# The early, chunk-wise router and the reordered hand-over of the first stages, in one kernel

## The chip, the cores and the metric

The kernel runs on one core of a Trainium2 chip. The core has TensorE (PE: matrix products and transposes into PSUM; PEld is its loading of weights), VectorE (DVE), ScalarE (ACT), GpSimd (POOL) and SyncE (SP), which issues most of the transfers. Each engine works through its own list of instructions in order, and they wait for each other by semaphores. The metric is the device time of one execution in microseconds.

## The reference, cut to what matters

The input x has 4 batches of 512 rows of 512. Four stages add to it, each on a layer norm of x:

```python
x = x + tanh(g_xattn[0]) * L0_xattn(layernorm(x), fside, ctx)   # stage A: int8-rounded gated expert
x = x + tanh(g_ffn[0])   * L0_ffn(layernorm(x), w_fc, w_proj)   # stage B: ternary weights, squared relu
x = x + tanh(g_xattn[1]) * L1_xattn(layernorm(x), ctx, mask, Wq, Wk, Wv, Wo)   # stage C: 16 heads
x = x + tanh(g_ffn[1])   * L1_ffn(layernorm(x), router_w, norm_w, ...)         # stage D: 2 of 8 experts
```

The router of stage D takes each row of the layer norm, scales it by its root mean square and by norm_w, multiplies by router_w, takes a softmax over 8 experts, keeps the two largest, divides them by their sum, and adds the two experts' outputs with these weights times 4.

## The kernel before, in words

**Tiling.** Rows lie on 128 partitions; a batch is 4 tiles of 128 rows, and x stays in SBUF as x_tok. A product in fp32 is made from an upper half (rounded to the format fp32r) and a lower half (the rest): ScalarE copies the upper half out of PSUM, VectorE subtracts it from PSUM to get the lower one (names with _hi and _lo), and TensorE makes three products, hi times hi, hi times lo and lo times hi (`three`, L1724).

**Stages A and B** run as one loop over batches (`iteration`, one on each engine: L628, L873, L1271, L1779). Step b computes A of batch b and, between its parts, B of batch b - 1 (`hidden` L1730 and `project` L1742, ten of each). The order on each engine is written out by hand. At the end of a step the batches hand over. TensorE ends the products of B for b - 1 and spreads a row of smoothing factors over the partitions (`smooth_rows`, L1662), then turns the normed rows of batch b in four chunks through two PSUM banks (`turn_normed`, L1753), where the third and fourth chunk wait until the lower halves of the first two are out (s_blo). ScalarE copies the factors' row (`evict_row`), makes the normed rows (`normed`, L826) and the upper halves (`turned_hi`). VectorE runs `norm_factors` (L1125), `smooth_x` for batch b + 1 (L1200: multiply, maximum of each row, scale, its inverse), the lower halves (`turned_lo`, L1242), `quantize_x`, `scale_w` (L1214, the weights' maximum and scale), then `add_feed` (L1248: x_tok += B's result of b - 1), and first in the next step `integers_x` (L1210, which writes qx). GpSimd multiplies the weights by the factors (`smoothed`, L601) and rounds them when their scale is there (`rounded`, L609); VectorE makes qw from that (`quantize_w`), and TensorE turns qx and qw for the product of A. At the very end (`iteration(B, ...)`) B of batch 3 runs beside the start of stage C, whose first layer norms (`next_stats`, `next_norm`) stand behind `add_feed` on VectorE.

**Stage C** handles two batches at a time (bp = 0, 1), 8 groups each of two heads and two batches. A group has four parts u = 0 to 3 (two heads of one batch, then of the other; `group`, L1404 on VectorE, L1914 on TensorE). In each part TensorE makes the scores of the next part, turns this part's probabilities and multiplies them by v; after parts 1 and 3 it multiplies by Wo (`project_out`, L1901) and VectorE adds the result to x_tok (L1444). The loop runs 7 groups, and the last one is written out. In bp = 1 batches 0 and 1 of x_tok are final already.

**Stage D** begins when the last addition is done. SyncE waits for it (L550), then loads the expert weights (24 transfers of 0.5 MB), and between them stores x_tok and the normed rows that the experts' rows are later gathered from (normed_rows). VectorE, ScalarE and TensorE work batch by batch: statistics, root (ScalarE's Sqrt), normed rows, transposes (L1990), upper and lower halves, logits for 8 experts (three products a chunk), logits back to rows (L1999); ScalarE sums squares for the root mean square (L1010). After the fourth batch VectorE scales the logits, ScalarE takes the exponential of all, VectorE finds the two largest for 16 tiles (L1513, L1516) and writes the choice as zeros and ones (chosen, L1523). From there the plan follows: counts on TensorE, positions, one-hot tables (L1562 on), and at last the list of rows to gather (row_token, L1588). The experts then run over 39 tiles of 128 rows; the expert weights are split on the way (`expert_hi` on ScalarE, `expert_lo` on VectorE).

Of the kernel before, what the change touches and what calls it, by code (L numbers as in the profile page):

```python
# [68 lines left out]
def flamingo_gated_kernel(nc, x, fside, ctx_in, mask, g_xattn, g_ffn, w_fc, w_proj,  # L69
# [19 lines left out]
    stats = buf(persistent, "stats", [P, TT, 6], FP32)  # L89
    mv = buf(persistent, "mean_var", [P, TT, 2], FP32)  # L90
    std = buf(persistent, "std", [P, TT], FP32)
    rstd = buf(persistent, "rstd", [P, TT], FP32)
    h_scale = buf(persistent, "h_scale", [P, 1], FP32)
# [120 lines left out]
    rwh = buf(pr_, "router_hi", [P, DT, NE], FP32R)  # L214
    rwl = buf(pr_, "router_lo", [P, DT, NE], FP32R)
    ssq = buf(pr_, "sum_sq", [P, B * TT], FP32)
    rms = buf(pr_, "rms", [P, B * TT], FP32)
    rms_inv = buf(pr_, "rms_inv", [P, B * TT], FP32)
    lgT = buf(pr_, "logitsT", [NE, S], FP32)
    lg = buf(pr_, "logits", [P, B * TT, NE], FP32)  # L220
    lmax = buf(pr_, "logit_max", [P, B * TT], FP32)
    pe_ = buf(pr_, "router_exp", [P, B * TT, NE], FP32)
# [41 lines left out]
    dxn = buf(pr_, "d_x_normed", [P, B * TT, D], FP32)  # L264
    pr_.close()
    xs.close()
# [21 lines left out]
    rw = buf(px, "router_scaled", [NE, D], FP32)  # L288
# [125 lines left out]
    s_ssq = sem("d_sum_sq")  # L414
    s_rms = sem("d_rms")
# [8 lines left out]
    s_cw = sem("d_chosen")  # L424
    s_xst = sem("d_normed_stored")
# [62 lines left out]
    def _(sp):  # L488
# [45 lines left out]
        for bp in range(2):  # L534
# [13 lines left out]
            with sp.Fori(bp, NG) as g:  # L548
                load_group(bp * NG + g, g)
        sp.wait_ge(s_yadd[1], LEAD + 2 * 2 * NG * 2)  # L550
        for b in range(B):
# [15 lines left out]
    def _(pool):  # L567
        for last_use in (s_ws1, s_ws2, s_bdone, s_h, s_cmT, s_blo, s_relu, s_yuse, s_w1, s_w2, s_q, s_y, s_ql, s_ol,
                         s_dxt, s_dxl, s_ssq, *s_exp, *s_max, *s_ptl, *s_yadd, s_yrow):
            pool.sem_inc(last_use, LEAD)  # L570
        G.memset(ident[:, :], 0.0).then_inc(c_pool, 1)
        G.memset(ones[:, :], 1.0)
        pool.wait_ge(c_pool, 1)
# [97 lines left out]

        def group(n0, grp, last):

            normalize(n0 + 1, 1)
            normalize(n0 + 2, 0)
# [7 lines left out]
            if last is not None:  # L683
                split_out(grp + 1)

        for bp in range(2):
# [4 lines left out]
            with pool.Fori(0, NG - 1) as g:  # L691
# [21 lines left out]
                        pattern=[[1, P]], channel_multiplier=-1).then_inc(s_iota, 1)  # L713

# [4 lines left out]
        def row_weights():  # L719

            wait_alone(pool, s_cw, 1, s_passed)
# [51 lines left out]
    def _(act):  # L773
# [99 lines left out]
        def iteration(b, main, feed, ahead, tern=False, first_c=False):  # L873
# [89 lines left out]
        def group(n0, m0, last, following=None):  # L963
# [29 lines left out]
        for bp in range(2):  # L993
# [9 lines left out]
            group(n0 + 4 * (NG - 1), m0 + 2 * (NG - 1), True, following=2 if bp == 0 else None)  # L1003
        def router_batch(b):
            for t in range(DT):
                act.wait_ge(s_dxt, LEAD + b * DT + t + 1)
                A.activation(dxh[:, t, :], ps[:, t, :], ACT.Copy).then_inc(s_dxh, 1)
            for i in range(TT):
                act.wait_ge(s_ssq, LEAD + b * TT + i)
                A.activation(ps[:, 6, :], dxn[:, bass.ds(b * TT + i, 1), :].rearrange("p o d -> p (o d)"), ACT.Square,  # L1010
                             accum_out=ssq[:, bass.ds(b * TT + i, 1)]).then_inc(s_ssq, 1)
            act.wait_ge(s_lgT, b + 1)
            A.activation(lgT[:, :], ps[0:NE, 4, :], ACT.Copy).then_inc(s_lgTE, 1)
# [6 lines left out]
        ln_std(LN_D)  # L1020
        with act.Fori(0, B - 1) as b:
            ln_std(LN_D + b + 1)
            router_batch(b)
        expert_hi(0)
        router_batch(B - 1)
        act.wait_ge(s_ssq, LEAD + B * TT)
        A.activation(rms[:, :], ssq[:, :], ACT.Sqrt, bias=eps_q[:, :], scale=1.0 / D).then_inc(s_rms, 1)
# [4 lines left out]
        for e in range(1, 4):  # L1032
            expert_hi(e)
# [28 lines left out]
        expert_hi(4)  # L1062
# [4 lines left out]
        expert_hi(5)  # L1067
# [3 lines left out]
        expert_hi(6)  # L1071
# [7 lines left out]
        for t in range(1, FLAT):  # L1079
            slot(t)  # L1080
            if t == 1:
                expert_hi(7)
# [15 lines left out]
    def _(dve):  # L1098
# [101 lines left out]
        def smooth_x(ch, b, k, x_):  # L1200
# [4 lines left out]
            ch.link(V.tensor_tensor(x_, x_, inv_row.broadcast_to([P, TT, width]), ALU.mult))  # L1205
            ch.link(V.tensor_reduce(rowmax[:, :], x_, AX.X, ALU.max, apply_absolute_value=True))
# [64 lines left out]
        def iteration(b, main, feed, ahead, tern=False):  # L1271
            if main:
# [3 lines left out]
                integers_x(0, xa[:, :, :])  # L1276
# [85 lines left out]
        quantize_x(ch, 0, 0, xa[:, :, :])  # L1362
        scale_w(ch, 0, 0)
# [12 lines left out]
        base = C_BASE + 12  # L1376

# [743 lines left out]
```

## Time and profile before

| what | value |
| --- | --- |
| median of three runs | 1667.03 us (1665.7 to 1668.28) |
| the profiled execution, its own time | 1666.42 us |
| its span, first to last instruction | 1664.5 us |
| mean granted TensorE clock | 0.951 |
| busy: PE, DVE, ACT, POOL | 86%, 61%, 47%, 34% |

The profile shows one execution. A busy share is a mean over stages with different limits, so the stretches and the order of time are what a prediction is read from. A matmul's end is modelled: back to back, a product of 512 columns is shown as 0.39 us though the next one starts 0.23 us after it. A bracket behind a row gives how long its engine was idle before it, and what ended that.

### The profile page before, as it was taken

The numbers are of one execution on the slowest core, as the hardware profiler recorded it, in microseconds if no ns is written. First come the engines' busy times: TensorE is split into PE (matmuls) and PEld (weight loads), VectorE is DVE, ScalarE is ACT, GpSimd is POOL, SyncE is SP. The second block draws the span as 40 slices with busy tenths as digits, with TensorE's granted clock in tenths as the row PEclk, the third lists the DMA queues.
The fourth block names the chain that finished last, engine by engine and source line by source line (L and its number), as shares of the span: only waits on it lengthen the run. The fifth ranks groups of instructions, "written<-read, shape, count | busy, mean of one in ns | idle before, by whom it ended". The sixth has DMA issues, their size and how long they took to land. (4 is left out here: it accounts for less than half of the span.)

```text
span 1664.5 us, 23919 instructions
## 1 busy us (share of the span) xinstructions
PE 1433.9 (86%) x7130; PEld 1146.6 (69%) x7131; DVE 1019.8 (61%) x2166; ACT 785.4 (47%) x1491; POOL 558.6 (34%) x585
## 2 busy tenths in 40 slices
PE   1458686877999999999987999999999995299997
PEld 1346565566788888888865888888888873178885
DVE  6886767554666666666666666666666657783332
ACT  2545353544554545545454554545455545353333
POOL 1133434323323342342331333332343310135554
PEclk9779898999999999999999999999999998599999
DMA  4201000010000000001002000000000009235664
GB/s 177 101 26 38 26 13 0 1 60 32 20 13 19 32 13 32 19 32 41 19 13 83 20 13 32 19 32 13 19 32 13 1 1 363 100 78 107 112 112 77
DMA packets 56302, 81.08 MB, mean 49 GB/s; under 512 B 3440, under 2 KB 32624, under 8 KB 56256
## 3 DMA queue, kind: packets, MB, share of 16 engines
q1 hardware_dynamic: 47520, 60.07, 10.4%
q0 software_dynamic: 8736, 20.45, 6.8%
q8 instruction: 22, 0.36, 0.1%
q14 instruction: 24, 0.20, 0.0%
HBM read 61.90 MB, written 18.61 MB: 48 GB/s over the span
## 5 line engine op out<-in xcount | busy, mean ns | idle before, releaser
L669 POOL TENSOR_SCALAR probs<-probs,row_sum_inv 128x512 f32<-128x512 f32 x256 | 176.1, 695 | 462.2 <-DVE row_sum_inv L1402 462.2
L973 ACT ACTIVATE probsT_hi<-ps 128x512 fp32r<-128x512 f32 x256 | 150.7, 590 | 238.4 <-PE ps L1887 238.4
L946 ACT ACTIVATE probs<-masked_scores,neg_max 128x512 f32<-128x512 f32 x256 | 184.7, 722 | 31.3 <-DVE neg_max L1383 30.3
L1414 DVE TENSOR_TENSOR probsT_lo<-ps,probsT_hi 128x512 fp32r<-128x512 f32 x256 | 176.6, 690 | 29.6 <-ACT probsT_hi L973 25.5
L1383 DVE CUSTOM_DVE_ANT_0 masked_scores<-ps,penalty 128x512 f32<-128x512 f32 x256 | 174.9, 684 | 31.9 <-DVE x_tok L1444 14.8
L1887 PE MATMUL ps<-ident,probs 128*128 128x128 f32 x1024 | 154.0, 273 | 1.8 <-DVE probsT_lo L1414 1.0
L1887 PEld LDWEIGHTS ps<-ident,probs 128*128 128x128 f32 x1024 | 128.0, 141 | 35.6 <-POOL probs L669 1.3
L1444 DVE SCALAR_TENSOR_TENSOR x_tok<-ps,y_gate,x_tok 128x512 f32<-128x512 f32 x128 | 96.1, 751 | 63.8 <-PE ps L1728 62.0
L1430 DVE TENSOR_TENSOR oT_lo<-ps,oT_hi 128x512 fp32r<-128x512 f32 x64 | 44.3, 692 | 139.5 <-ACT oT_hi L985 139.5
L1726 PE MATMUL ps<-kT_hi,qT_hi 128*128 128x512 f32 x256 | 110.1, 430 | 6.9 <-DVE neg_max L1383 3.9
L1726 PE MATMUL ps<-xT_hi,wq_hi 128*128 128x512 f32 x256 | 111.5, 435 | 0.4 <-PE ps L1749 0.4
L1894 PE MATMUL ps<-probsT_hi,v_hi 128*128 128x512 f32 x256 | 107.8, 421 | 0.0
L626 POOL TENSOR_TENSOR relu_sq_lo<-relu_sq,relu_sq_hi 128x512 fp32r<-128x512 f32 x40 | 52.5, 1312 | 150.7 <-ACT relu_sq_hi L851 150.4
L1726 PE MATMUL ps<-wo_hi,oT_hi 128*128 128x512 f32 x256 | 100.0, 391 | 3.2 <-DVE ctxT_lo L1341 1.7
L1897 PE MATMUL ps<-probsT_lo,v_hi 128*128 128x512 f32 x256 | 101.4, 396 | 0.0
L1895 PE MATMUL ps<-probsT_hi,v_lo 128*128 128x512 f32 x256 | 101.0, 395 | 0.0
L1728 PE MATMUL ps<-xT_hi,wq_lo 128*128 128x512 f32 x256 | 100.9, 394 | 0.0
L1727 PE MATMUL ps<-xT_lo,wq_hi 128*128 128x512 f32 x256 | 100.9, 394 | 0.0
L1728 PE MATMUL ps<-kT_hi,qT_lo 128*128 128x512 f32 x256 | 100.8, 394 | 0.0
L1727 PE MATMUL ps<-kT_lo,qT_hi 128*128 128x512 f32 x256 | 100.6, 393 | 0.0
L1727 PE MATMUL ps<-wo_lo,oT_hi 128*128 128x512 f32 x256 | 99.9, 390 | 0.0
L1728 PE MATMUL ps<-wo_hi,oT_lo 128*128 128x512 f32 x256 | 99.7, 389 | 0.0
(322 smaller groups left out, 3402.4 us busy)
## 6 DMA issues: line engine op xcount, KB each, us to landing
wq_raw<-in_L_xattn_Wq SPq DMA_DIRECT2D x16, 512.0 KB, 3.1
wo_raw<-in_L_xattn_Wo SPq DMA_DIRECT2D x16, 512.0 KB, 3.2
x_tok<-in_x SPq DMA_DIRECT2D x4, 1024.0 KB, 7.5
gate_up<-in_fside_BxS2xS SPq DMA_DIRECT2D x4, 1024.0 KB, 5.4
out_y<-x_tok SPq DMA_DIRECT2D x4, 1024.0 KB, 8.8
expert_raw<-in_L_ffn_gate_w SPq DMA_DIRECT2D x8, 512.0 KB, 8.5
expert_raw<-in_L_ffn_up_w SPq DMA_DIRECT2D x8, 512.0 KB, 8.8
expert_raw<-in_L_ffn_down_w SPq DMA_DIRECT2D x8, 512.0 KB, 8.9
```

The source lines that it names most:

```text
L669: ins = G.tensor_scalar(pr[h][:, i, :], pr[h][:, i, :], rinv[h][:, i:i + 1], 1.0, ALU.mult, ALU.mult)
L946: A.activation(pr[h][:, i, :], sm[i][:, :], ACT.Exp, bias=nbias[h][:, i:i + 1], scale=-1.0, accum_out=rsum[h][:, i:i + 1]).then_inc(s_exp[ ...
L973: A.activation(pTh[:, i, :], ps[:, 2 + i % 2, :], ACT.Copy).then_inc(s_pth, 1)
L1383: V.tensor_tensor_reduce(out=sm[i][:, :], in0=ps[:, i % 2, :], in1=pen[:, bl, :], scale=-SCALE, scalar=3.0e38, op0=ALU.add, op1=ALU.min, a ...
L1414: V.tensor_tensor(pTl[:, i, :], ps[:, 2 + i % 2, :], F32R_AS_F32(pTh[:, i, :]), ALU.subtract).then_inc(s_ptl[i % 2], 1)
L1726: T.matmul(bank, ah, bh, start=first, stop=False)
L1727: T.matmul(bank, ah, bl_, start=False, stop=False)
L1728: return T.matmul(bank, al, bh, start=False, stop=last)
L1887: mm = T.transpose(ps[:, 2 + i % 2, j * P:(j + 1) * P], pr[h][:, j, i * P:(i + 1) * P], ident[:, :])
L1894: T.matmul(ps[:, 5, :], vh[bl][:, i, :], pTh[:, i, :], start=(i == 0), stop=False)
L1895: T.matmul(ps[:, 5, :], vl[bl][:, i, :], pTh[:, i, :], start=False, stop=False)
L1897: mm = T.matmul(ps[:, 5, :], vh[bl][:, i, :], pTl[:, i, :], start=False, stop=(i == TT - 1))
```

## The change

**The router.** The layer-norm statistics and normed rows of batches 0 and 1 are made in the last attention group of bp = 1 (batch 0 in parts 0 and 1, batch 1 in parts 2 and 3), and some statistics of batches 2 and 3 too. The inverse root is a power of -0.5 on GpSimd, with one Newton step on VectorE (`root_inverse`), in place of ScalarE's Sqrt and a reciprocal. The mean square of the normed rows is computed from the variance, not from ScalarE's squares. The router weights are scaled, turned and split before attention ends, upper and lower half side by side (16 columns), so that a chunk takes two products, not three. TensorE turns batch 0 before the last output product and chunk t of batch b + 1 behind the products of chunk t of batch b. The two largest logits are found per batch without scaling (`top_two`), and the weights of the two experts come from one exponential of their scaled difference. `row_weights` on GpSimd waits for that (s_tw) instead of the choice. Normed stores 0 and 1 are issued before the expert weights, 2 and 3 after the first four experts. One `expert_hi` moves from ahead of the plan to behind it.

**The hand-over.** `add_feed` moves ahead of `smooth_x`, `turned_lo` moves into `smooth_x` behind the multiply, `integers_x` moves ahead of `scale_w` into the step before, and on ScalarE `normed` moves ahead of `evict_row`.

```diff
@@ SyncE @@
+        store_normed(0)
+        store_normed(1)
         sp.wait_ge(s_yadd[1], LEAD + 2 * 2 * NG * 2)
...
             if b < 2:
                 store_x(2 + b)
-            sp.wait_ge(s_dxn, b + 1)
-            sp.dma_start(normed_rows[b * S:(b + 1) * S, :].rearrange("(n p) d -> p n d", p=P),
-                         dxn[:, b * TT:(b + 1) * TT, :]).then_inc(s_xst, 16)
+            if b == 1:
+                store_normed(2)
+                store_normed(3)
@@ GpSimd @@
+        def inverse_root(k, into, x_, n):
+            wait_alone(pool, s_var, LN_D + k, s_passed)
+            G.tensor_tensor(into, x_, exponent[:, :].broadcast_to([P, n]), ALU.pow).then_inc(s_std, 1)
@@ ScalarE, end of a step @@
             if main:
                 ln_std(LN_B + b)
+            if main:
+                normed(b)
             if ahead:
                 evict_row(b + 1, 0)
             if main:
-                normed(b)
                 turned_hi(b)
@@ ScalarE, router @@
+        router_hi(0)
+        for b in range(B):
+            if b + 1 < B:
+                router_hi(b + 1)
+            logits_out(b)
+            if b == 1:
+                expert_hi(0)
         act.wait_ge(s_lc, 1)
-        A.activation(pe_[:, :, :], lg[:, :, :], ACT.Exp).then_inc(s_lexp, 1)
+        A.activation(ratio2[:, :], margin[:, :], ACT.Exp).then_inc(s_lexp, 1)
@@ VectorE, smooth_x @@
             ch.link(V.tensor_tensor(x_, x_, inv_row.broadcast_to([P, TT, width]), ALU.mult))
+            if turned is not None:
+                turned_lo(turned)
@@ VectorE, end of a step @@
+                if feed:
+                    add_feed(b - 1)
                 if ahead:
                     ch = Chain(dve, c_main, (b + 1) * MAIN_LINKS)
-                    smooth_x(ch, b + 1, 0, xa[:, :, :])
-                turned_lo(b)
-                if ahead:
+                    smooth_x(ch, b + 1, 0, xa[:, :, :], turned=b)
                     quantize_x(ch, b + 1, 0, xa[:, :, :])
+                    integers_x(0, xa[:, :, :])
                     scale_w(ch, b + 1, 0)
-            if feed:
+                else:
+                    turned_lo(b)
+            elif feed:
                 add_feed(b - 1)
@@ VectorE, new @@
+        def root_inverse(into, x_, t_, k):
+            dve.wait_ge(s_std, LN_D + k)
+            rc.link(V.tensor_tensor(t_, into, into, ALU.mult))
+            rc.link(V.tensor_tensor(t_, t_, x_, ALU.mult))
+            rc.link(V.tensor_scalar(t_, t_, -0.5, 1.5, ALU.mult, ALU.add))
+            rc.link(V.tensor_tensor(into, into, t_, ALU.mult))
@@ VectorE, last attention group @@
                     if more_s and i:
                         inverse_sum(n + 1, i - 1, 1 - h)
+                    if router and u == 3 and i == 0:
+                        early_root(1, TT)
+                    if router and u == 3 and i in (1, 2):
+                        V.bn_stats(late_stats[:, i - 1, :], xt[:, 2 * TT + i - 1, :])
...
+                if router and u in (0, 2):
+                    early_sums(u // 2, early_tiles(u // 2, range(TT)))
+                    early_variance(u // 2, TT)
+                if router and u == 1:
+                    early_root(0, TT)
+                if router and u in (1, 3):
+                    early_apply(u // 2)
...
+                if router and u == 3:
+                    router_weights()
+                    router_lo(0)
@@ VectorE, behind attention @@
+        early_variance(2, 2 * TT)
...
+        router_lo(1, (0, 1))
+        early_root(2, 2 * TT)
+        early_apply(2)
+        router_lo(1, (2, 3))
+        early_apply(3)
+        rc.link(V.tensor_tensor(rms_t[:, :], early_rstd[:, :], early_rstd[:, :], ALU.mult))
+        rc.link(V.tensor_tensor(rms_t[:, :], rms_t[:, :], early_mv[:, :, 1], ALU.mult))
+        V.tensor_scalar(rms_x[:, :], rms_t[:, :], 1.0, Q_EPS, ALU.mult, ALU.add).then_inc(s_var, 1)
+        router_lo(2)
+        top_two(0)
+        router_lo(3)
+        root_inverse(rms_inv[:, :], rms_x[:, :], rms_t[:, :], 4)
+        expert_lo(0)
+        top_two(1)
+        top_two(2)
+        rc.link(top_two(3))
@@ TensorE @@
+        def router_product(b):
+            if b:
+                pe.wait_ge(s_lgTE, b)
+            for t in range(DT):
+                pe.wait_ge(s_dxl, LEAD + b * DT + t + 1)
+                T.matmul(ps[0:2 * NE, 4, :], rwc[:, t, :], dxh[:, t, :], start=(t == 0), stop=False)
+                T.matmul(ps[0:NE, 4, :], rwc[:, t, 0:NE], dxl[:, t, :], start=False,
+                         stop=(t == DT - 1)).then_inc(s_lgT, 1)
+                if b + 1 < B:
+                    router_turn(b + 1, t)
...
+                    if router and u == 3:
+                        pe.wait_ge(s_rws, 1)
+                        for t in range(DT):
+                            mm = T.transpose(ps[:, 4, t * NE:(t + 1) * NE], rw_raw[:, t * P:(t + 1) * P], ident[0:NE, 0:NE])
+                        mm.then_inc(s_rwT, 1)
+                        for t in range(DT):
+                            router_turn(0, t)
                     project_out(grp, n, m0 + bl)
```

## Rows read from the trace of the kernel before

**Rows 1.** Stretches: from:to, us; busy (instructions) per engine; PEclk, DMA share, GB/s

```profile
1290.00:1330.00 40.00, 40.00 (x202) 32.90 (x201) 26.10 (x60) 19.73 (x44) 13.99 (x17) 1.00 0.00 1
...
1375.00:1410.00 35.00, 19.92 (x107) 12.08 (x108) 26.68 (x64) 18.82 (x44) 0.50 (x3) 0.80 1.06 372
...
1424.00:1458.00 34.00, 6.72 (x75) 6.07 (x76) 30.96 (x109) 11.15 (x6) 5.63 (x8) 0.51 0.07 22
```

**Rows 2.** Timeline, batch 1 to 2: start, us, engine, line, operation [idle before]

```profile
182.24 1.15 PE L1658 MATMUL ps<-ident,smooth 128*128 128x128 f32 x8 [0.28 <-PE ps L1749]
...
184.44 2.29 DVE L1205 TENSOR_TENSOR a_x_normed<-a_x_normed,ps 128x2048 f32<-128x2048 f32 x1 [3.51 <-PE ps L1658]
...
190.08 1.29 DVE L1246 TENSOR_TENSOR b_xT_lo<-ps,b_xT_hi 128x512 fp32r<-128x512 f32 x2
...
194.21 0.80 PE L1738 MATMUL ps<-b_xT_hi,ternary_fc_T 128*128 128x512 f32 x1 [1.41 <-DVE b_xT_lo L1246]
...
201.30 1.28 DVE L1212 TENSOR_SCALAR qx<-a_x_normed 128x2048 bf16<-128x2048 f32 x1
...
201.47 3.67 POOL L613 TENSOR_SCALAR w_smoothed<-w_smoothed,w_scale_inv 128x512 f32<-128x512 f32 x4
...
202.64 1.89 PE L1674 MATMUL ps<-identb,qx 128*128 128x128 bf16 x16 [2.27 <-DVE qx L1212]
...
214.56 1.16 PE L1658 MATMUL ps<-ident,w_scale 128*128 128x128 f32 x8 [1.03 <-ACT qwT L816]
```

**Rows 3.** Timeline, batch 0 to 1: waiting transposes, and the next rounding

```profile
110.11 1.97 PE L1761 MATMUL ps<-ident,x_normed 128*128 128x128 f32 x8 [5.70 <-DVE b_xT_lo L1246]
...
122.99 2.70 POOL L613 TENSOR_SCALAR w_smoothed<-w_smoothed,w_scale_inv 128x512 f32<-128x512 f32 x4
```

**Rows 4.** Timeline, batch 3 to the next stage: feed-forward addition, first transposes after it

```profile
347.34 2.72 DVE L1253 SCALAR_TENSOR_TENSOR x_tok<-ps,y_scale,x_tok 128x512 f32<-128x512 f32 x4
...
355.51 1.53 PE L1776 MATMUL ps<-ident,x_normed 128*128 128x128 f32 x8 [4.11 <-DVE x_normed L1121]
```

**Rows 5.** Timeline of the last attention group: idle before oT_lo and output product

```profile
1335.65 0.69 DVE L1430 TENSOR_TENSOR oT_lo<-ps,oT_hi 128x512 fp32r<-128x512 f32 x1 [3.47 <-ACT oT_hi L985]
...
1343.59 0.69 DVE L1430 TENSOR_TENSOR oT_lo<-ps,oT_hi 128x512 fp32r<-128x512 f32 x1 [1.01 <-ACT oT_hi L985]
...
1359.18 0.69 DVE L1430 TENSOR_TENSOR oT_lo<-ps,oT_hi 128x512 fp32r<-128x512 f32 x1 [1.13 <-ACT oT_hi L985]
...
1366.77 0.47 PE L1726 MATMUL ps<-wo_hi,oT_hi 128*128 128x512 f32 x1 [1.46 <-issue]
...
1372.51 0.75 DVE L1444 SCALAR_TENSOR_TENSOR x_tok<-ps,y_gate,x_tok 128x512 f32<-128x512 f32 x1 [0.61 <-PE ps L1728]
```

**Rows 6.** Timeline of the router: one of each step of VectorE, and a product

```profile
1375.55 2.47 DVE L1109 BATCH_NORM_STATS2 stats<-x_tok 128x6 f32<-128x512 f32 x4 [0.66 <-POOL before L712]
...
1379.13 1.91 DVE L1121 TENSOR_SCALAR d_x_normed<-x_tok,mean_var,rstd 128x512 f32<-128x512 f32 x4
...
1384.80 2.48 DVE L1486 TENSOR_TENSOR d_xT_lo<-ps,d_xT_hi 128x512 fp32r<-128x512 f32 x4 [0.85 <-ACT d_xT_hi L1007]
...
1396.48 0.40 PE L1726 MATMUL ps<-d_xT_hi,router_hi 128*8 128x512 f32 x1 [1.90 <-DVE d_xT_lo L1486]
...
1411.11 3.70 DVE L1480 TENSOR_TENSOR expert_lo<-expert_raw,expert_hi 128x512 fp32r<-128x512 f32 x6 [4.17 <-ACT expert_hi L1018]
...
1424.52 1.19 DVE L1513 MAX8 top<-router_exp 128x8 f32<-128x8 f32 x16 [0.36 <-ACT router_exp L1029]
...
1429.04 0.50 DVE L1523 TENSOR_TENSOR chosen<-iota_e,top_index_f 128x128 bf16<-128x128 f32 x2
```

**Rows 7.** GpSimd's instructions nearest to a power: shortest kind, longest

```profile
1431.02 0.66 POOL L726 CAST combine_part<-combine 128x32 bf16<-128x32 f32 x1 [0.17 <-POOL combine L725]
...
100.40 8.19 POOL L606 TENSOR_TENSOR w_smoothed<-gate_up,smooth_row 128x2048 f32<-128x2048 f32 x1 [9.09 <-ACT smooth_row L804]
```

**Rows 8.** Transfers of 1372 to 1470: queue, packets, MB, share of 16 engines

```profile
q1 hardware_dynamic: 13792, 18.88, 53.9%
```

More of the change, by code:

```diff
@@ L961, in evict_q, with group @@
             A.activation(qh[h][:, :], ps[:, bank, :], ACT.Copy).then_inc(s_qh, 1)
-        def group(n0, m0, last, following=None):
+        def group(n0, m0, last, following=None, router=False):
             for u in range(4):
@@ L1002, in _, with router_hi, logits_out @@
                 group(n0 + g * 4, m0 + g * 2, False)
-            group(n0 + 4 * (NG - 1), m0 + 2 * (NG - 1), True, following=2 if bp == 0 else None)
-        def router_batch(b):
+            group(n0 + 4 * (NG - 1), m0 + 2 * (NG - 1), True, following=2 if bp == 0 else None, router=bp == 1)
+        def router_hi(b):
             for t in range(DT):
                 act.wait_ge(s_dxt, LEAD + b * DT + t + 1)
+                if b:
+                    act.wait_ge(s_lgT, (b - 1) * DT + t + 1)
                 A.activation(dxh[:, t, :], ps[:, t, :], ACT.Copy).then_inc(s_dxh, 1)
[L1008 to L1013, printed above, removed]
+        def logits_out(b):
+            act.wait_ge(s_lgT, b * DT + DT)
+            A.activation(lgT[:, :], ps[0:2 * NE, 4, :], ACT.Copy).then_inc(s_lgTE, 1)
         def expert_hi(e):
@@ L1018, in expert_hi @@
             A.activation(w_hi[:, s, :], w_raw[s][:, :], ACT.Copy).then_inc(s_whi, 1)
[L1020 to L1027, printed above, removed]
+        router_hi(0)
[5 more added lines that the diff above has]
+                expert_hi(0)
         act.wait_ge(s_lc, 1)
-        A.activation(pe_[:, :, :], lg[:, :, :], ACT.Exp).then_inc(s_lexp, 1)
+        A.activation(ratio2[:, :], margin[:, :], ACT.Exp).then_inc(s_lexp, 1)
         act.wait_ge(s_xst, 16 * B)
-        for e in range(1, 4):
+        for e in range(1, 3):
             expert_hi(e)
@@ L1061, in _ @@
         act.wait_ge(s_hotw, 1)
-        expert_hi(4)
+        expert_hi(3)
         hi_rows(0)
@@ L1066, in _ @@
         act.wait_ge(s_winv, 1)
-        expert_hi(5)
+        expert_hi(4)
         silu(1)
@@ L1070, in _ @@
         hi_gated(0)
-        expert_hi(6)
+        expert_hi(5)
         def slot(t0, pair=0):
@@ L1080, in _ @@
             slot(t)
-            if t == 1:
-                expert_hi(7)
+            if t <= 2:
+                expert_hi(5 + t)
         loops = (NTILE - 2 - FLAT) // NY
@@ L1362, in _ @@
         quantize_x(ch, 0, 0, xa[:, :, :])
+        integers_x(0, xa[:, :, :])
         scale_w(ch, 0, 0)
@@ L1402, in inverse_sum, with group @@
             V.reciprocal(rinv[h][:, i:i + 1], rsum[h][:, i:i + 1]).then_inc(s_rinv, 1)
-        def group(bp, n0, m0, last, following=None):
+        def group(bp, n0, m0, last, following=None, router=False):
             for u in range(4):
@@ L1445, in group @@
                                                ALU.mult, ALU.add).then_inc(s_yadd[j % 2], 1)
+                        if router and u == 3 and j:
+                            dve.wait_ge(s_yadd[(j - 1) % 2], LEAD + m * 2 + (j - 1) // 2 + 1)
+                            V.bn_stats(stats[:, j - 1, :], xt[:, 3 * TT + j - 1, :])
                     dve.wait_ge(s_yadd[1], LEAD + m * 2 + 2)
@@ L1912, in project_out, with router_turn, router_logits, group @@
                 mm.then_inc(s_y, 1)
-        def group(grp, n0, m0, last, following=None):
+        def router_turn(b, t):
+            if t == 0:
+                pe.wait_ge(s_dxn, b + 1)
+            pe.wait_ge(s_dxl, LEAD + max(0, (b - 1) * DT + t + 1))
+            for j in range(TT):
+                mm = T.transpose(ps[:, t, j * P:(j + 1) * P], dxn[b][:, j, t * P:(t + 1) * P], ident[:, :])
+            mm.then_inc(s_dxt, 1)
+        def router_product(b):
+            if b:
+                pe.wait_ge(s_lgTE, b)
[6 more added lines that the diff above has]
+                    router_turn(b + 1, t)
+        def router_logits(b):
+            pe.wait_ge(s_lgTE, b + 1)
+            for j in range(TT):
+                c = (b * TT + j) * 2 * NE
+                mm = T.transpose(ps[:, 5 + b % 3, c:c + 2 * NE], lgT[:, j * P:(j + 1) * P], ident[0:2 * NE, 0:2 * NE])
+            mm.then_inc(s_lg, 1)
+        def group(grp, n0, m0, last, following=None, router=False):
             for u in range(4):
```

178 lines of the change are left out of this document (100 added, 78 removed).

## The prediction

> **What bounds the kernel now.** I read the table of stretches first, because no engine's share over the whole span says where time is lost. In attention TensorE is busy in all 40.00 us of a stretch of 40; in the router stage (1375 to 1410) it is busy for 19.92 of 35 us, and in the plan behind it (1424 to 1458) for 6.72 of 34, at a granted clock of 0.51 [rows 1]. So the attention loop is bound by TensorE, and nothing there may be delayed, while the router and plan are chains of waits. I then read the order of time around the two places that the change touches: where one batch of the first stages hands over to the next [rows 2 to 4], and the last attention group with the router behind it [rows 5, 6].
>
> The hand-over shows TensorE waiting three times within 20 us: for the lower halves of the transposed rows (1.41 us), for qx (2.27) and for the evicted qwT (1.03) [rows 2]. VectorE is behind all three. Its order is multiply, maximum, scales, then the lower halves, then quantizing, the weights' maximum, the feed-forward addition, and only then qx.
>
> The router is slower than it need be because it begins when attention has ended. The last addition of attention ends at 1373.26 (1372.51 + 0.75) [rows 5]; the choice of experts is out at 1429.54 (1429.04 + 0.50) [rows 6]. That is 56.3 us in which TensorE, ScalarE and VectorE pass one batch at a time.
>
> **The hand-over, from batch 1 to 2 (2 to 3 is the same).** The feed-forward addition (2.72 us [rows 4]) moves ahead of the multiply. VectorE was idle there for 3.51 us, but the addition must wait for TensorE's last product, which ended just before the row at 182.24 [rows 2]: it would run from 182.1 to 184.8, and the multiply slips by 0.4 us from 184.44. The lower halves of the first two chunks started at 190.08, after maximum and scales; now they follow the multiply, at 187.1, and TensorE can turn the last two chunks beside them. The hidden products start at about 190.6 in place of 194.21: 3.6 us earlier. Then come maximum and scales (3.3 us), quantizing (1.9 with its gaps) and qx (1.28): qx is there at 196.8 and not at 202.6, when the two hidden products (6.2 us) are just done, so the wait of 2.27 goes. What is late next is the weights' side. Their maximum, of the same 2048 columns as the multiply and its 2.29 us, now stands behind qx: their scales are out at 199.4, 0.7 later than before. GpSimd's rounding starts at 199.8, no longer at 201.47; it takes 2.70 us where no qx runs beside it [rows 3] and 3.67 where one does [rows 2], so qw comes 1.7 to 2.6 us sooner, plus the statistics that no longer stand behind qx. The product after it (214.56) waits for ScalarE's eviction of qwT, and ScalarE's queue comes forward with the hidden products. I work out 4.0 us there when rounding and qw (2.0) decide and 4.9 when the shorter rounding holds, and take 4.0 for each of the two hand-overs.
>
> One page bears on the rounding. In its own words the Trainium skill ("SBUF — State Buffer", Who interferes with whom) says that a VectorE instruction that uses both ports locks GpSimd out for its whole length. The two rows agree: 3.67 beside qx against 2.70. By that rule the hand-over is worth 4.9 us, and the sum comes out 1.8 us lower.
>
> *Batch 0 to 1.* There TensorE waited 5.70 us for the lower halves [rows 3]. VectorE is kept by the ternary weights before its multiply, so only the swap of the lower halves with maximum and scales counts: 2.7 us, less one eviction step; I take 2.6.
>
> *Batch 3 to the end.* Here the lower halves come after the addition: about one of them later (0.65 us), since the addition waits for the last product and they were due before it could end. But the addition (2.72) no longer stands ahead of the next stage's statistics, for whose result TensorE waited 4.11 us [rows 4]. Gain 2.0.
>
> Sum of the hand-overs: 2.6 + 4.0 + 4.0 + 2.0 = 12.6 us. From below: if the weights' side alone sets the pace, the middle two give 1.7 each, sum 8.0. From above: 4.9 each and a clock that stays up, below.
>
> **The last attention group pays.** The early statistics of batches 0 and 1 stand in VectorE's queue ahead of work that attention waits for.
> - Part 0: four statistics, their merging and a sum, 3.3 us (1330.3 to 1333.6), ahead of qT_lo, kT_lo and oT_lo. VectorE was idle for 3.47 us before oT_lo [rows 5]: hidden.
> - Part 1: root correction (four chained small instructions, 0.2 us each) and applying (1.91 [rows 6]), 2.7 us into an idle 1.01 [rows 5]. oT_lo slips from 1343.6 to 1345.3, TensorE needs it 0.6 us after it otherwise would: +0.5.
> - Part 2: another 3.3 us into 1.13 idle: oT_lo and the first lower half of part 3 slip by 2.2 and 1.4.
> - Part 3: root correction, two statistics (0.62 each) and applying. The last lower half comes 2.2 us later, oT_lo ends 2.7 us later (1369.35). TensorE fills this with 20 transposes of the router, for which it had only the 1.46 us idle before the output product [rows 5]: that product starts at 1369.6, not 1366.77. Then VectorE's lower halves of batch 0 (2.48) stand ahead of the additions, and TensorE waits 0.85 for a bank.
>
> The last addition ends at 1373.26 + 0.5 + 3.4 = 1377.2, 3.9 us later; SyncE's queue of expert weights waits for it and starts as much later. It has two normed stores less behind that point (2.1 of 18.88 MB [rows 8]), and at the 372 GB/s of [rows 1] its 16.8 MB are in by about 1423; the last pair of experts is first touched in the second slot, later still. The normed stores are in at about 1406, when ScalarE wants them.
>
> **The router after that, along VectorE's queue,** with prices from [rows 6]: four statistics 2.47 and merging with links and sum 1.2; lower halves of batches 1 to 3, 3 x 2.48 = 7.4; applying 2 x 1.91 = 3.8; two root corrections 1.6 and the mean-square correction 0.6; expert_lo 3.70; the choice per batch, four times 1.5 (16 maxima are 1.19, and the 4.52 us between their start and the start of the choice hold 16 searches and some 1.0 of small steps; to these each batch adds two sums from PSUM and its own links) = 6.0; indices and choice 0.8. Sum 27.6, with 0.8 for ScalarE's expert_hi ahead of batch 3's evictions: 28.4 us. The choice is out at 1405.6, not 1429.54: 23.9 earlier. ScalarE's squares, its Sqrt with the table load and the exponential over all experts are gone from the chain. The exponential of one margin, and three small steps behind it, stand in the plan: +0.65. In the first expert slots one expert_hi more lies behind attention's data: +0.4. Router and plan: -22.9.
>
> **What the trace does not show.** GpSimd's power has no row. The nearest ones are a cast of 32 elements, 0.66 us, and from above the longest of GpSimd's instructions, 8.19 [rows 7]. Power 1 has 9 us of cover (variance at 1333.6, needed at 1342.6), power 4 some 6; powers 2 and 3 have 1.3 each, in which VectorE does other lower halves. I take 0.7, the nearest row: nothing sticks out. At 8.19 it would be 2 x 6.9 and 2 more, +16. A product with 16 weight columns and transposes of 16 rows I price as those of 8.
>
> **Sum.** The profiled execution took 1666.42 us (span 1664.5); 1666.4 - 12.6 - 22.9 = 1630.9. The median of three is 0.6 above it: **1631.5**.
>
> **Rivals.**
> - *The router's chain is longer than VectorE's queue.* Every batch goes TensorE, ScalarE, VectorE and back; with gaps of some 2 us TensorE may fall to its lower level (1.2 GHz). For it: the old chain held 0.85 us of waiting per batch, clock 0.80 in 1375 to 1410 [rows 1]. Against: behind a gap of 1.90 us a product still took 0.40, full clock [rows 6]. Two products and turns of 3.8 us at half rate are +7: 1638.5.
> - *The clock stays up at the hand-overs.* There the first 12 hidden products come 0.43 apart, later ones 0.23: 0.80 is the busy time of the first two rows at 194.21 [rows 2]. With less idle ahead this stretch may vanish: 2 x 2.4 and 1.0, so 1625.7. Against: TensorE still idles between chunks.
> - *Slower: GpSimd's power is a long program.* Each call holds a queue that VectorE waits for. With c us a call, the loss is (c - 9) + 2 (c - 1.3) + (c - 6); it eats the 35.5 gained from c = 13.3 us, far above the 8.19 for 2048 elements. At 15 us: 1631.5 + 42 = 1674.
> - *It does not do what it says:* the waits are elsewhere and the time stays within 0.2% (3.3 us, about what a measurement of this kernel can tell from no change).
>
> **Chances.** The sum 0.62, with a range of its own of 1625 to 1638; the longer chain 0.21; the clock 0.11; the power 0.04; no effect 0.02. The range 1622 to 1645 takes in both middle rivals and most of the power's upper bound. Faster 0.94, same 0.02, slower 0.04.
>
> **What would show it.** Right: hidden products some 3.5 us after the multiply ends, no wait for qx; the last addition of attention 3 to 4.5 us later against the start of its group; from there to the choice 26 to 31 us; GpSimd's power under 1.3 us. Wrong: a power of several us with VectorE idle behind it; TensorE at half clock between the end of attention and the choice; qx waited for at the hand-over, or the hidden products less than 2 us sooner after the multiply than the 7.5 us (186.7 to 194.2) of now.

## The result

The changed kernel takes 1636.01 us (median of four, 1635.36 to 1640.21), the kernel before 1666.37: a ratio of 0.9825, 95% interval 0.9809 to 0.9842. That is 30.4 us less; 35.5 were forecast. The profiled execution of after has a span of 1633.6 us against 1664.5, 30.9 less, and its mean granted clock is 0.951, as before. Time is counted below by the profiled pair, as the prediction counted it.

Four points that both kernels pass cut the 30.9 us into stages. TensorE enters the attention loop at 411.93 and 402.23 (first product of keys and queries). The last addition of attention ends at 1373.26 and 1367.98, the choice at 1429.54 and 1397.96, the plan (row_token) at 1450.51 and 1419.54.

| stage | forecast, us | measured, us |
|---|---|---|
| hand-over 0 to 1 | -2.6 | -2.7 |
| hand-over 1 to 2 | -4.0 | -3.7 |
| hand-over 2 to 3 | -4.0 | -3.2 |
| batch 3 to the attention loop | -2.0 | -3.2 |
| second halves of batches 1, 2, 3 | 0 | +1.1, +1.1, +1.0 |
| attention up to its last group | 0 | +0.5 |
| last attention group | +3.9 | +3.95 |
| last addition to choice | -27.9 | -26.3 |
| plan | +0.65 | +0.6 |
| expert slots and end | +0.4 | +0.1 |

The first five rows come from the start of the same TensorE instruction in both traces: where the distance between the two grows, time is won. The table is one pair of executions. The old router, for one, took 56.28 us in before and 57.13 and 58.97 in the profiles of e1 and e4, which have it unchanged.

The hand-over from batch 1 to 2 in the timeline of after, VectorE, TensorE and GpSimd (start, us, engine, line, operation, idle before it and what ended it), against [rows 2]:

```profile
183.16 2.27 DVE L1233 TENSOR_TENSOR a_x_normed<-a_x_normed,ps 128x2048 f32<-128x2048 f32 x1
185.47 1.29 DVE L1276 TENSOR_TENSOR b_xT_lo<-ps,b_xT_hi 128x512 fp32r<-128x512 f32 x2
...
189.59 0.79 PE L1838 MATMUL ps<-b_xT_hi,ternary_fc_T 128*128 128x512 f32 x1 [1.41 <-DVE b_xT_lo L1276]
...
193.89 1.23 DVE L1242 TENSOR_SCALAR qx<-a_x_normed 128x2048 bf16<-128x2048 f32 x1
...
195.18 1.07 PE L1774 MATMUL ps<-identb,qx 128*128 128x128 bf16 x16 [0.19 <-DVE qx L1242]
...
197.94 2.72 POOL L630 TENSOR_SCALAR w_smoothed<-w_smoothed,w_scale_inv 128x512 f32<-128x512 f32 x4 [1.29 <-DVE w_scale_inv L1250]
...
203.03 1.89 PE L1774 MATMUL ps<-identb,qw 128*128 128x128 bf16 x16 [2.40 <-DVE qw L1256]
```

The hidden products start 4.2 us after the multiply's end, not 7.5, where some 3.5 were forecast. qx is waited for 0.19 us, not 2.27, as forecast. The rounding takes 2.72, not 3.67, which the prediction held possible but did not take. Not forecast is the last row: TensorE now waits 2.40 us for qw, and the 16 transposes behind the wait take 1.89 us at the lower clock level (granted 0.50 from 203 to 205), where those of qx took 1.07 at full clock (1.00 from 195.0 to 196.2).

At the end of batch 3 the wait of [rows 4] is down from 4.11 to 1.48 us (timeline of after, TensorE):

```profile
347.00 1.09 PE L1876 MATMUL ps<-ident,x_normed 128*128 128x128 f32 x8 [1.48 <-DVE x_normed L1149]
```

The router in the timeline of after, against [rows 6, 7]:

```profile
1367.23 0.75 DVE L1537 SCALAR_TENSOR_TENSOR x_tok<-ps,y_gate,x_tok 128x512 f32<-128x512 f32 x1
...
1371.42 1.64 POOL L691 TENSOR_TENSOR early_rstd<-early_variance,exponent 128x8 f32<-128x8 f32 x1 [16.99 <-DVE early_variance L1432]
...
1373.09 0.17 DVE L1420 TENSOR_TENSOR mean_var<-early_rstd 128x8 f32<-128x8 f32 x1 [0.66 <-POOL early_rstd L691]
...
1376.21 1.11 PE L2019 MATMUL ps<-ident,d_x_normed 128*128 128x128 f32 x4 [3.28 <-DVE d_x_normed L1441]
...
1379.86 2.90 POOL L691 TENSOR_TENSOR rms_inv<-mean_square,exponent 128x16 f32<-128x16 f32 x1 [4.01 <-DVE mean_square L1601]
...
1382.63 2.75 ACT L1047 ACTIVATE expert_hi<-expert_raw 128x3072 fp32r<-128x3072 f32 x1
...
1385.89 2.49 DVE L1454 TENSOR_TENSOR d_xT_lo<-ps,d_xT_hi 128x512 fp32r<-128x512 f32 x4 [1.50 <-ACT d_xT_hi L1038]
...
1389.12 3.70 DVE L1591 TENSOR_TENSOR expert_lo<-expert_raw,expert_hi 128x512 fp32r<-128x512 f32 x6
...
1391.10 0.42 PE L2037 MATMUL ps<-ident,logitsT 16*128 16x16 f32 x4 [0.68 <-ACT logitsT L1042]
...
1397.47 0.49 DVE L1617 TENSOR_TENSOR chosen<-iota_e,top_index_f 128x128 bf16<-128x128 f32 x2
```

From 1367.98 to 1397.96 are 29.98 us. VectorE's own queue is 27.1 of them; it stood still for 0.66 (a power), 0.52 and 0.21 (evictions behind TensorE at its lower clock) and 1.50 (evictions behind expert_hi). The table of stretches of after (columns as in [rows 1]) shows the same:

```profile
1366.00:1376.00 10.00, 5.78 (x36) 3.72 (x34) 9.13 (x26) 2.86 (x5) 4.38 (x15) 0.89 0.70 217
1376.00:1383.00 7.00, 5.63 (x26) 3.96 (x26) 6.20 (x15) 3.14 (x6) 2.90 (x1) 0.67 1.03 372
1383.00:1398.00 15.00, 6.68 (x44) 3.95 (x42) 12.89 (x75) 5.46 (x7) 0.00 (x0) 0.87 1.07 388
```

VectorE (third engine) is busy nearly throughout, TensorE in some half of the time, and its granted clock falls to 0.67 in the middle.

### The profile page after: what moved, and what is told of

Read it like the earlier page. It is cut to its first block and busy times, and to the rows that moved or that the text cites. A ratio compares the mean times of both kernels' runs of the same rounds, so it can differ in the third digit from the quotient of the medians.

```text
span 1633.6 us, 23798 instructions
## 1 busy us (share of the span) xinstructions
PE 1428.0 (87%) x7114; PEld 1144.0 (70%) x7115; DVE 1025.8 (63%) x2190; ACT 771.0 (47%) x1452; POOL 563.3 (34%) x590
## 5 line engine op out<-in xcount | busy, mean ns | idle before, releaser
L1493 DVE TENSOR_TENSOR probsT_lo<-ps,probsT_hi 128x512 fp32r<-128x512 f32 x256 | 176.6, 690 | 28.4 <-ACT probsT_hi L1001 25.0
```

The costliest lines, as they stand in the source:

```text
L1493: V.tensor_tensor(pTl[:, i, :], ps[:, 2 + i % 2, :], F32R_AS_F32(pTh[:, i, :]), ALU.subtract).then_inc(s_ptl[i % 2], 1)
```

## The experiments

**Where the second halves lose a microsecond.** Nothing in the second half of a batch was edited, yet each one cost a microsecond. The timelines of VectorE, GpSimd and TensorE around qw of batch 1, before:

```profile
165.46 0.69 DVE L1226 TENSOR_SCALAR qw<-w_smoothed 128x1024 bf16<-128x1024 f32 x1 [1.45 <-POOL w_smoothed L613]
165.46 1.83 POOL L626 TENSOR_TENSOR relu_sq_lo<-relu_sq,relu_sq_hi 128x512 fp32r<-128x512 f32 x1
166.21 0.62 PE L1674 MATMUL ps<-identb,qw 128*128 128x128 bf16 x8 [1.89 <-DVE qw L1226]
```

and after:

```profile
162.65 1.79 DVE L1256 TENSOR_SCALAR qw<-w_smoothed 128x1024 bf16<-128x1024 f32 x1 [1.46 <-POOL w_smoothed L630]
162.63 1.26 POOL L643 TENSOR_TENSOR relu_sq_lo<-relu_sq,relu_sq_hi 128x512 fp32r<-128x512 f32 x1
164.50 0.62 PE L1774 MATMUL ps<-identb,qw 128*128 128x128 bf16 x8 [3.00 <-DVE qw L1256]
```

The same two instructions start within 0.02 us of each other, since both are let go when GpSimd's rounding ends. Before, the rows have one start, and by their lengths VectorE came first: qw took 0.69 and GpSimd's subtraction 1.83. After, GpSimd came first: it took 1.26, and qw was held up and took 1.79. Batch 2 shows the same (0.69 before, 1.80 after).

Batch 3 does not. There qw took 1.79 us before as well, and TensorE waited as long for it; what differs is the clock behind the wait, which is 1.00 before (327.2 to 327.9) and 0.50 after (319.7 to 320.8). Before, then after:

```profile
327.27 0.62 PE L1674 MATMUL ps<-identb,qw 128*128 128x128 bf16 x8 [2.99 <-DVE qw L1226]
319.72 1.03 PE L1774 MATMUL ps<-identb,qw 128*128 128x128 bf16 x8 [3.00 <-DVE qw L1256]
```

Theory for batches 1 and 2: the one that starts first holds up the other, and TensorE, which waits for qw, pays. Two runs made GpSimd wait for qw, and made it come first:

```diff
 # e3, on after, GpSimd; j is the place in the batch, 8 in the second half
-    square_lo(b - 1, j)
+    square_lo(b - 1, j, 2 * b + 2 if main and j == 8 else None)   # waits for s_qw
 # e4, on before, VectorE, ahead of qw of the second half
+    V.tensor_copy(std_spare[:, :], ones[:, 0:1])
```

> The kernel after with one wait more: GpSimd's relu_sq_lo of the second half of a batch starts behind qw, not beside it. Theory: GpSimd and VectorE cannot work on their memory at once here; qw falls from 1.79 to 0.69 us in batches 1 to 3, TensorE's wait for it from 3.0 to 1.9 us, and the time by 2 x 1.1 and about 1.0 where the clock fell: 1636.0 - 3.2 = 1632.8, to 1631.7 if batch 3 gives both. Rival: qw is long for a reason of its own (its data, the clock): it stays at 1.79 and the time at 1636.

Measured: 1632.66 us, ratio 0.9797 (0.9781 to 0.9814). The theory holds: qw takes 0.69 us in all three batches, and TensorE's wait is 1.89. The gain on after is 0.0028 of before, 4.7 us, where 3.2 to 4.3 were expected.

```profile
162.28 0.69 DVE L1258 TENSOR_SCALAR qw<-w_smoothed 128x1024 bf16<-128x1024 f32 x1 [1.45 <-POOL w_smoothed L630]
163.32 1.28 POOL L645 TENSOR_TENSOR relu_sq_lo<-relu_sq,relu_sq_hi 128x512 fp32r<-128x512 f32 x1 [1.15 <-DVE qw L1258]
163.03 0.62 PE L1776 MATMUL ps<-identb,qw 128*128 128x128 bf16 x8 [1.89 <-DVE qw L1258]
```

> The kernel before with one tiny copy of VectorE (128x1, some 0.15 us) ahead of qw in the second half of each batch. Theory: which of GpSimd's relu_sq_lo and VectorE's qw starts first decides who is held up; the copy lets GpSimd be first, qw goes from 0.69 to 1.7 us or more in batches 1 and 2, and the time by 2 x 1.1 and 4 x 0.15: 1666.4 + 2.8 = 1669.2. Rival: there is no race of two engines, the copy costs its own length: 1666.4 + 0.6 = 1667.0.

Measured: 1670.1 us, ratio 1.0017 (1.0007 to 1.0027). The number of the theory came out, but not all of its way.

```profile
165.49 0.15 DVE L1228 COPY spare<-ones 128x1 f32<-128x1 f32 x1 [1.45 <-POOL w_smoothed L614]
165.56 1.73 DVE L1229 TENSOR_SCALAR qw<-w_smoothed 128x1024 bf16<-128x1024 f32 x1
165.48 1.27 POOL L627 TENSOR_TENSOR relu_sq_lo<-relu_sq,relu_sq_hi 128x512 fp32r<-128x512 f32 x1
```

qw was held up in all three batches, so the start decides. All profiles of the orders without the added wait or copy (before, after, e1, e2, e6, e7, e9, e12) agree: in batches 1 to 3 qw of the second half took 1.77 to 1.80 us wherever the subtraction's row starts 0.01 us or more ahead of it, and 0.69 in every other case. But this trace enters the attention loop at 411.37, no later than before (411.93). The microsecond was lost, and TensorE's clock gave it back. TensorE's transposes of colmax come 1.65 us later than before (226.78 against 225.13); behind them before ran at the lower clock and e4 did not (before, then e4; columns as in [rows 1], the granted clock is the third figure from the end):

```profile
226.00:230.00 4.00, 4.00 (x13) 3.10 (x12) 3.32 (x16) 0.72 (x3) 0.49 (x1) 0.57 0.00 0
226.00:230.00 4.00, 3.22 (x16) 2.76 (x17) 2.74 (x11) 2.34 (x5) 1.29 (x1) 1.00 0.00 0
```

By the next qx the two are level (245.39 and 245.37). From 284 to 287 the same happens again (0.56 and 1.00). The profiled execution lost its time in the router (58.97 us from the last addition to the choice, before 56.28), for which these runs show no cause.

**Each part by itself.** e1 is the kernel before with the hunks of the hand-over alone, e2 the kernel after without them. Beside the hunks of the change above these two belong to it:

```diff
 # VectorE
-                integers_x(0, xa[:, :, :])      # first in a step
...
         quantize_x(ch, 0, 0, xa[:, :, :])
+        integers_x(0, xa[:, :, :])             # ahead of the first step
```

> The kernel before with the reordered hand-over alone. Theory: the two parts of the change add up, and the hand-overs are worth the 9.7 us by which TensorE is ahead when the attention loop begins in the trace of after (414.19 against 404.49): 1666.4 - 9.7 = 1656.7, and qw of the second halves of batches 1 and 2 takes 1.79 us as in after. Rival: the hand-overs are worth the forecast 12.6 and the router's edits took 3 us of it: 1653.8.

Measured: 1656.31 us, ratio 0.9931 (0.9918 to 0.9945), attention loop at 400.25. The time is the theory's, though the interval just takes in the rival's (1653.8, 0.992). Against the expectation qw took 1.79 us in batch 1 alone, and 0.69 in batches 2 and 3.

> The kernel after with the order of before at the hand-overs: the router's part alone. Theory: 30.9 - 9.7 = 21.2 us: 1645.2, qw of the second halves in 0.69 us for batches 1 and 2 as in before. Rival: the early router work costs the first stages 3 us (more buffers, another place in memory): then this kernel loses them too, 1642 if the 12.6 of the hand-overs were full, or slower than 1648 if the router's part is what was mis-sized.

Measured: 1643.59 us, ratio 0.9856 (0.9838 to 0.9873). Against the expectation qw took 1.78 to 1.80 in all three batches, in the old order; the router took 29.97 us from last addition to choice, as in after. So the change did not fix who comes first; it is open in either order.

By the ratios the parts are worth 11.5 and 24.0 us (each to some 2 to 3 us), together 35.5, which is the forecast; by the profiled spans 9.7 and 22.0, together 31.7. Both at once measured 29.2 and 30.9. That 6 us of the medians are missing when both are made, and under 1 of the spans, these runs don't explain.

**The same kernel again**, without an edit.

> The kernel after, unchanged, beside the others of this call. If qw's length in the second halves is settled by chance from one execution to the next, its times spread over some 3 us and its profile may show 0.69 in place of 1.79 in a batch; if it is fixed by the kernel, the profile shows 1.79 in all three again. The ratio to before as measured, 0.9825, within 0.002.

Measured: ratio 0.9827 (0.9801 to 0.9853), single times from 1632.42 to 1642.14. The first of the two holds: with nothing changed, qw of batch 1 went the other way:

```profile
162.23 0.69 DVE L1256 TENSOR_SCALAR qw<-w_smoothed 128x1024 bf16<-128x1024 f32 x1 [1.46 <-POOL w_smoothed L630]
162.25 1.80 POOL L643 TENSOR_TENSOR relu_sq_lo<-relu_sq,relu_sq_hi 128x512 fp32r<-128x512 f32 x1
162.99 0.62 PE L1774 MATMUL ps<-identb,qw 128*128 128x128 bf16 x8 [1.90 <-DVE qw L1256]
```

Batch 2 as well (0.69), batch 3 not (1.77); the attention loop began at 400.44 and not 402.23. The 3.2 us of the three second halves in the table are thus one draw. So are other rows: qw of batch 1's first half starts at 124.10 here and at 122.92 in after.

**Both halves behind qw**: as e3, with place 1 of the batch behind qw of the first half too.

> The kernel after with GpSimd's relu_sq_lo behind qw in both halves of a batch. Theory: as in the run with the second halves alone (0.9797 of before), and qw of the first halves falls from 2.31, 1.71 and 2.28 us to about 1.2, which TensorE waits for (1.1, 2.4 and 2.2 us): 1.1 + 0.5 + 1.0 = 2.6 less, 1630.1, ratio 0.9781. Rival: what TensorE waits for there is relu_sq_lo as much as qw; the later one is then late, and the time stays at 0.9797 or above.

Measured: 1632.63 us, ratio 0.9793 (0.9774 to 0.9813), no different from e3. The interval has room for the theory's 0.9781 too; the trace speaks for the rival. qw of the first halves does fall to 1.19 to 1.23 us, but then TensorE waits for the subtraction put behind it:

```profile
200.77 1.07 PE L1776 MATMUL ps<-identb,qw 128*128 128x128 bf16 x16 [1.63 <-DVE qw L1258]
...
202.49 0.79 PE L1851 MATMUL ps<-ternary_proj_T,relu_sq_hi 128*128 128x512 f32 x1 [0.65 <-POOL relu_sq_lo L645]
```

**The second part of the last attention group.** There two of the root's four small steps took 0.62 and 0.65 us beside GpSimd's normalizing, and oT_lo followed all of it (after):

```profile
1333.49 0.62 DVE L1421 TENSOR_TENSOR mean_var<-mean_var,early_variance 128x4 f32<-128x4 f32 x1
1334.15 0.65 DVE L1422 TENSOR_SCALAR mean_var<-mean_var 128x4 f32<-128x4 f32 x1
...
1336.86 0.69 DVE L1520 TENSOR_TENSOR oT_lo<-ps,oT_hi 128x512 fp32r<-128x512 f32 x1
```

```diff
 # e6, on after, VectorE, part 1 of the last group
-    early_root(0, TT); early_apply(0)             # ahead of oT_lo
+    early_root(0, TT); early_apply(0, (0, 1))     # behind oT_lo, ahead of qT_lo
+    early_apply(0, (2 + j,))                      # behind additions 0 and 1
```

> The kernel after with the root correction and the applying of batch 0 moved in the last attention group: not ahead of the second part's oT_lo, but behind it (two tiles ahead of qT_lo, two between the additions). Theory: the 1.4 us that the second part loses (its last addition is 7.8 us ahead of before, the part before it 9.2) come from that stand ahead of oT_lo, where two of the small steps also took 0.62 and 0.65 beside GpSimd in place of 0.16: 1636.0 - 1.4 = 1634.6. Rival: the part is late for TensorE's sake or for GpSimd's power; then 1636.0, or later by what now stands between the additions (1637).

Measured: 1638.42 us, ratio 0.9831 (0.9813 to 0.9850): no gain seen, though the interval takes in the theory's 1.4 us. The stretch behaved as expected: from the last addition of the part before to that of part 1 are 29.09 us (after 30.49, before 29.07). But the last part gave back 0.5 (24.36 against 23.82), and the first expert's products, which take 0.50 at full clock in after, start at the lower clock level here (0.51 from 1422 to 1426, after 1.00 at the same place):

```profile
1422.37 0.79 PE L2158 MATMUL ps<-expert_hi,rowsT_hi 128*128 x1 [0.88 <-ACT rowsT_hi L1065]
```

From the first of these products to the end e6, e10 and e11 take 206.9 to 207.3 us, and the two profiles of after 204.8 and 205.5. The slow start is in all four profiles with this edit (these and e8) and in none of the ten others, so chance is unlikely; how the edit brings it about these runs don't show.

**The first expert's work out of the router.**

```diff
 # e7, on after; e9 the same but for the last two lines
 ScalarE:  expert_hi(0) behind logits_out(3), was behind logits_out(1)
 VectorE:
-    expert_lo(0); top_two(1); top_two(2); top_two(3)
+    top_two(1); top_two(2); top_two(3)
     # behind the weighted one-hot; expert_lo(1) from here to behind lo_rows(0)
-    expert_lo(1)
+    expert_lo(0)
     # e7: expert_lo(t + 2) behind slot t, was t + 3
     # e9: expert_lo(2) behind lo_rows(1), then t + 3 as in after
```

> The kernel after with the first expert's halves moved out of the router: expert_hi(0) behind the router's last eviction on ScalarE, expert_lo(0) from ahead of the last three choices to behind the weighted one-hot, each later expert_lo one place later. Theory: VectorE's queue sets the router's end, so the choice comes 3.7 (expert_lo) and up to 1.5 us (its wait for an eviction behind expert_hi) earlier: 25 to 26 us behind the last addition in place of 30.0; the first slots give some of it back, as VectorE has 5.2 us of work in a slot of 4.4 there: net 2 to 5 us, 1631 to 1634. Rival: TensorE's and ScalarE's chain sets the end (logits of batch 3 were out at 1391.5, the choice at 1398.0): the choice comes at most 1.5 us earlier, and the slots lose 3.7: slower than after, 1638.

Measured: 1673.91 us, ratio 1.0044 (1.0029 to 1.0058): 36 us slower than after. The choice came as the theory had it, 25.6 us behind the last addition (1393.87 - 1368.28). The loss lies in the slots, ten times what either theory gave it:

```profile
1437.98 0.79 PE L2152 MATMUL ps<-expert_hi,rowsT_hi 128*128 x1 [5.22 <-DVE expert_lo L1590]
1449.41 0.79 PE L2152 MATMUL ps<-expert_hi,rowsT_hi 128*128 x1 [4.99 <-DVE expert_lo L1590]
...
1434.15 3.69 DVE L1590 TENSOR_TENSOR expert_lo<-expert_raw,expert_hi 128x512 fp32r<-128x512 f32 x6
1442.82 0.42 DVE L1695 TENSOR_TENSOR gated<-ps,silu 128x256 f32<-128x256 f32 x1 [4.99 <-ACT silu L1071]
1445.58 3.69 DVE L1590 TENSOR_TENSOR expert_lo<-expert_raw,expert_hi 128x512 fp32r<-128x512 f32 x6
```

TensorE waits for expert_lo, VectorE waits for the gate that follows that product, and only behind the gate comes the next expert_lo: 11.4 us for this tile (1449.41 - 1437.98) and 11.4 to 12.4 for the next four, where a slot of after is under 5. A lead of one expert had closed a ring; I had priced the edit as one late instruction.

> The first expert's halves moved behind the plan as in the run that lost 36 us, but the third expert_lo now stands behind lo_rows of the second tile, ahead of its gate, so that VectorE is again two experts ahead of TensorE. Theory: the loss came from the order alone, one expert_lo in each turn of a ring VectorE, TensorE, ScalarE; without it the 4.4 us of the earlier choice remain, less 0.8 by which the gate of the second tile is late: 1636.0 - 3.6 = 1632.4, ratio 0.980. Rival: the expert weights are not there in time when the choice is 4.4 us earlier; the slots give it all back: 0.9825 or above.

Measured: ratio 0.9797 (0.9779 to 0.9814), 4.7 us less than after: the theory, and the rival's 0.9825 lies outside the interval. The choice is again 25.6 us behind the last addition, and the slots take 205.4 us from the first product to the end (after 204.8 and 205.5).

**Together.** e10 is e3 and e6 on one kernel, e8 is e5, e6 and e7, e11 is e3, e6 and e9; their edits are those shown.

> The kernel after with relu_sq_lo of the second halves behind qw, and with batch 0's root and applying split around the additions of the second part. Theory: 0.9797 of before by the first, 1.4 us less by the second (the second part of the last attention group ends 9.2 and not 7.8 us ahead of before, against its start): ratio 0.9789. Rival: what the split gains in the second part is lost in the last one, where TensorE waits for the router's transposes anyway: 0.9797.

Measured: ratio 0.9802 (0.9783 to 0.9821): nearer to the rival. The theory's 0.9789 lies inside the interval, but neither here nor in e6 does the split show a gain.

> All three edits of this call on the kernel after. Theory: they lie in different stages and add up: 5.9 (both behind qw) + 1.4 + 2 to 5 = 9.3 to 12.3 less than 1636.0, so 1624 to 1627, ratio 0.974 to 0.976. Rival: an earlier end of attention starts the expert weights' transfers no earlier against the choice, and the first slots wait for them: the gain of the first expert's move is lost, 1629.

Measured: ratio 1.0031 (1.0019 to 1.0044); it holds the ring of e7, and says nothing on the sum.

> All edits that should pay, on the kernel after: relu_sq_lo of the second halves behind qw, batch 0's applying split, the first expert's halves behind the plan with the third one's brought forward. Theory: they add up: 0.9825 - (4.6 + 1.4 + 3.6) / 1667 = 0.9767, 1626.5. Rival: the experts' weights bound the slots once the choice is early enough: 0.9789.

Measured: 1630.38 us, ratio 0.9774 (0.9757 to 0.9790): the quickest kernel here, 2.26% below before and some 8.5 us below after. With the split at nothing, the gains of the wait and of the first expert's move would make 0.9769 together, so they fit a sum; the interval just reaches the rival's 0.9789.

## Why the prediction came out as it did

The time lies inside the range of 1622 to 1645, 4.5 us above the forecast of 1631.5. The order of events was right in the main; one stretch was left out, and of the terms that hit, two did so by luck.

*Hand-overs, 12.6 forecast, 12.8 measured for the edited stretches.* The order of events was as worked out, but the sum is close because terms were off in opposite directions. From 1 to 2 and 2 to 3 the gain was 3.7 and 3.2, not 4.0. The hidden products come 4.1 us behind the start of the lower halves in both kernels (194.21 - 190.08 and 189.59 - 185.47), and the prediction gave them 3.5. The weights' maximum behind qx was seen, but not that TensorE would then stand 2.40 us before qw and run at the lower clock behind it. So the time that the shorter rounding saved, 4.9 by the forecast's other price, did not come through. Batch 3 gave 3.2, not 2.0: the wait before the next stage fell from 4.11 [rows 4] to 1.48, and the ternary products behind it ran at the higher clock.

*The missed step: an instruction's length taken from one row.* The second halves were costed at nothing because nothing was edited. But qw's 0.69 us in batches 1 and 2 was the result of who came first by 0.02 us or less. The prediction used the Trainium skill ("SBUF — State Buffer", Who interferes with whom) for one direction, VectorE locking GpSimd out. The same section says that issue order decides who blocks, and the traces agree in both directions: 0.69 beside 1.83, 1.79 beside 1.26. In the profiled pair this is 2.2 of the 4.6 us by which its gain fell short of 35.5; another 1.0, in batch 3, is the clock behind an equal wait. Over many executions it is an average: the three kernels with the order of after in the first stages and no wait (after, e12, e6) measured 0.9825, 0.9827 and 0.9831, the three with the wait and no other paying edit (e3, e5, e10) 0.9797, 0.9793 and 0.9802; the means differ by 0.003, 5 us. That is more than 1.1 us in each of three batches; these runs don't show where the rest comes from.

*Last attention group, 3.9 forecast, 3.95 measured.* The sum was right by luck, its parts not: part 1 cost 1.4, not 0.5 (two small steps at four times their price), and the rest 2.5, not 3.4. The last part was lucky a second time: with the same code it took 23.8 us in after, e2, e3 and e12, and 25.5 in e5, e7 and e9 (in e9 the granted clock was 0.50 from 1359.7 to 1364.7, in after 1.00 from 1350 on).

*Router, 28.4 forecast, 29.98 measured.* VectorE's queue was sized well (27.1 against 27.6). What was mis-sized is its standing still: 2.9 us and not 0.8. GpSimd's power, taken as 0.7, took 1.02 to 1.05 us for 4 columns, 1.64 for 8 and 2.90 for 16: near the lower bound, but two of the four calls missed the prediction's own sign of being right, a power under 1.3, and the call of 8 columns stuck out of its cover by 0.66. The evictions of batch 3 cost 1.50, and the lower clock at most 0.73. Not all of the 1.50 is expert_hi's: in e9, where it no longer stands ahead of them, VectorE still waits 1.12 for the same four, and the choice came 4.4 us earlier for both moves, 3.70 of which are expert_lo.

*The rivals.* Of the longer chain, the mechanism appeared (3.28 us of idle, then 1.11 for transposes that take 0.60, at a granted clock of 0.50 from 1376.2 to 1380), and with it one of the prediction's signs of being wrong; but its price did not: on VectorE's queue it came to at most 0.73, not 7. The clock stayed up no better: the hidden products ran slow for 7 rows in place of 11, and the slow stretch moved to qw. (The prediction counts 12, and reads the 0.80 at 194.21 as two rows; it is the first one alone.) The long power and no effect are excluded by the rows above. What stays open beside the clock: 0.5 us spread evenly over attention, and why the medians of the two parts add up to more than both together.

## What to carry to other kernels

Where two engines that hold each other up are let go by the same event, a row gives the length of one outcome, not of the instruction; look at what starts within a few hundredths beside it, and let the one that nobody waits for stand behind the other. When work is pushed out of a chain, count the lead that its consumers keep: one place fewer in a loop can turn hidden work into a ring. Where one queue sets a stage, add up its idle gaps from their releasers as carefully as its work.

## What the runs showed of the hardware

Which of the two engines came first was not fixed by the kernel: unchanged, it gave 1.79, 1.80, 1.79 us for qw in one profile and 0.69, 0.69, 1.77 in another. GpSimd's power costs by the column, some 0.16 us for each beyond the first four ((2.90 - 1.02) / 12). And TensorE's clock behind a wait was not settled by that wait: after 3.00 us of idle for qw, eight transposes took 0.62 us in batch 1 of after (granted clock 1.00 from 164.5 to 165.2) and, after another 3.00, 1.03 in batch 3 (0.50 from 319.7 to 320.8).
